# A four-layer graph network on one core: scores placed by stage, row sums on GpSimd, the last layer's arithmetic in steps

## What was changed

By stage, other tiles are scored by maximum: 4 more of 64 in each of stages 1 to 6, 24 more in stage 7, one fewer in stages 8 to 14 and 16 to 22, and there at other places. For layers 1 and 2, GpSimd adds up the 64 blocks of the sums' right side as they are written, so that one matmul of 64 columns takes the place of eight of 512, and its result is asked for four tiles earlier. In the last layer, the arithmetic that finishes a column is cut from two pieces into five, each placed behind one block of adj_f. In layer 0, each chunk comes in one transfer with one semaphore instead of two.

```diff
--- before.py
+++ after.py
@@ -40,7 +40,9 @@
 HIGH_BITS = -4096
 ACT_BLOCKS = (0, 3, 6)
 DVE_BLOCKS = (1, 2, 4, 5, 7)
+COLUMN_STEPS = ((3, 0), (3, 3), (4, 0), (4, 3), (6, 1))
 NORM_BOUND = 8.25
+MAX_TILES = (2, 5, 7, 10, 13, 15, 19, 21, 24, 26, 31, 34, 37, 40, 43, 46, 49, 52, 55, 58, 60, 61, 63)
 
 
 def build(nc, x, adj, ent, W0, a0, W1, a1, W2, a2, UT, out):
@@ -69,6 +71,16 @@
             return True
         if L == LAYERS - 1 and s == NS - 1:
             return u < 2
+        if L == 0 and s == NS - 1:
+            return u % 4 == 0
+        if L == 0 and u >= TS // 2:
+            return u % 2 == 0
+        if L > 0 and s == 0 and SB <= u < 5 * SB:
+            return u % 4 != 2
+        if L > 0 and s == 0 and u >= 5 * SB:
+            return u % 2 == 0
+        if L > 0 and 0 < s < NS - 1:
+            return u not in MAX_TILES
         return u % 8 not in (2, 5, 7)
 
     relus_to, maxes_to = [], []
@@ -103,7 +115,7 @@
     S1_AT0, R2_AT0 = (58, 59), (60, 61)
     S1_AT, R2_AT = (59, 60), (61, 62)
     LATE_R2_AT = (49, 51)
-    HSUM_FROM = 38
+    HSUM_AT = 40
     EMPTY_AT, EMPTY_AT_FIRST = (44, 45), (59, 60)
     COLUMNS_AT = 31
     LAST_TROW_AT = {33: 0, 35: 1, 36: 2}
@@ -133,7 +145,7 @@
                 if two_part(S):
                     if L > 0 and u in LAST_TROW_AT:
                         count_fill(("trow", L, NS - 1, LAST_TROW_AT[u]))
-                    if L > 0 and u == HSUM_FROM + SB - 1:
+                    if L > 0 and u == HSUM_AT:
                         count_fill(("hsum", L))
                     if u == late_parts_at(S):
                         count_fill(("parts", version(S)))
@@ -246,6 +258,7 @@
         half = sb("half", [P, SB], F32)
 
         x_aug = h_mem[:, :].rearrange("p (b f) -> p b f", f=F)
+        x_sum = wa_rows[:, 0, 0, :]
         acc_t = e_x[:, :, :].rearrange("p b f -> p (b f)")
         den_t = e_o[:, :, :].rearrange("p b f -> p (b f)")
 
@@ -310,7 +323,7 @@
         trow0_ps = sem("trow0_ps")
         trow0_done = sem("trow0_done")
         cleared = sem("cleared")
-        raw_in = [[sem(f"raw_in{i}_{h}") for h in range(2)] for i in range(SLOTS)]
+        raw_in = [sem(f"raw_in{i}") for i in range(SLOTS)]
         bytes_done = sem("bytes_done")
         stored = [sem(f"stored{i}") for i in range(SLOTS)]
         chunk_in = [sem(f"chunk_in{i}") for i in range(SLOTS)]
@@ -342,6 +355,8 @@
         st_done = sem("st_done")
         cols_done = sem("cols_done")
         aug_done = sem("aug_done")
+        aug_step = sem("aug_step")
+        x_summed = sem("x_summed")
         parts_done = sem("parts_done")
         adj_done = sem("adj_done")
         adj_done_a = sem("adj_done_a")
@@ -414,13 +429,10 @@
                 pool.wait_ge(pool_step, steps[0])
 
             def load(g):
-                for h in range(2):
-                    if before_of[g] is not None:
-                        pool.wait_ge(mask_done, SB * (before_of[g] + 1))
-                        pool.wait_ge(stored[slot_of[g]], 16 * fills_of[before_of[g]])
-                    blocks = slice(HALF * h, HALF * h + HALF)
-                    pool.dma_start(chunk(g)[:, blocks, :], adj_chunks[g // NS, g % NS, :, blocks, :])\
-                        .then_inc(raw_in[slot_of[g]][h], 16)
+                if before_of[g] is not None:
+                    pool.wait_ge(mask_done, SB * (before_of[g] + 1))
+                    pool.wait_ge(stored[slot_of[g]], 16 * fills_of[before_of[g]])
+                pool.dma_start(chunk(g), adj_chunks[g // NS, g % NS, :, :, :]).then_inc(raw_in[slot_of[g]], 16)
 
             pool.memset(ident[:, :], 0.0).then_inc(ident_step, 1)
             pool.memset(ones[:, :], 1.0).then_inc(consts_done, 1)
@@ -461,8 +473,24 @@
                 blocks = slice(SB * c, SB * c + SB)
                 pool.wait_ge(pv_done, KT * L - TS + SB * (c + 1))
                 pool.wait_ge(x_done, NS * (L - 1) + c + 1)
-                pool.memset(x_aug[:, blocks, F - 1:F], 1.0)
+                pool.memset(x_aug[:, blocks, F - 1:F], 1.0).then_inc(aug_step, 1)
                 pool.tensor_copy(x_aug[:, blocks, 0:F - 1], x_cur[:, blocks, 0:F - 1]).then_inc(aug_done, 1)
+                pool.wait_ge(aug_step, NS * (L - 1) + c + 1)
+                pool.wait_ge(aug_done, NS * (L - 1) + c + 1)
+                if L > 1 and c == 0:
+                    pool.wait_ge(sums_split, L)
+                for b in range(SB):
+                    block = x_aug[:, SB * c + b, :]
+                    if c == 0 and b == 0:
+                        last = pool.tensor_copy(x_sum, block)
+                    else:
+                        last = pool.tensor_tensor(x_sum, x_sum, block, ALU.add)
+                    if b < SB - 1:
+                        then(last)
+                if c == NS - 1:
+                    last.then_inc(x_summed, 1)
+                else:
+                    then(last)
 
             pool.wait_ge(ent_in, 16)
             for g in range(SLOTS):
@@ -811,7 +839,11 @@
             def split_sums(L):
                 hs = e_o[:, 1, :]
                 dve.wait_ge(fill_done, fill_no[("hsum", L)] + 1)
-                dve.tensor_reduce(hs, misc.rearrange("p (b f) -> p f b", b=SB), AX_X, ALU.add).then_inc(fill_copied, 1)
+                if L == 0:
+                    last = dve.tensor_reduce(hs, misc.rearrange("p (b f) -> p f b", b=SB), AX_X, ALU.add)
+                else:
+                    last = dve.tensor_copy(hs, misc[:, 0:F])
+                last.then_inc(fill_copied, 1)
                 dve.wait_ge(fill_copied, fill_no[("hsum", L)] + 1)
                 then(split_parts(hs, [sum_parts[:, i, :] for i in range(PARTS)], e_o[:, 0, :]))
                 then(dve.tensor_scalar(sum_rows[:, :], sum_parts[:, 0, :], sum_at[:, 0:1], None, ALU.mult))
@@ -921,7 +953,7 @@
                 g, h = m // 2, m % 2
                 part = slice(HALF * W * h, HALF * W * h + HALF * W)
                 words = chunk(g).rearrange("p b w -> p (b w)")[:, part].bitcast(I32)
-                dve.wait_ge(raw_in[slot_of[g]][h], 16 * fills_of[g])
+                dve.wait_ge(raw_in[slot_of[g]], 16 * fills_of[g])
                 dve.tensor_scalar(words, words, ONE_EACH, NO_EDGE_SHIFT, ALU.bitwise_xor, ALU.logical_shift_left)\
                    .then_inc(bytes_done, 1)
 
@@ -969,7 +1001,7 @@
                                 dve.wait_ge(st_done, S)
                                 split_t(L, slice(NB - SB, NB))
                                 columns(L, slice(NB - SB, NB)).then_inc(cols_done, 1)
-                            if u == HSUM_FROM + SB:
+                            if u == HSUM_AT + 2:
                                 split_sums(L)
                         if s == NS - 2 and L < LAYERS - 1 and u == COLUMNS_AT:
                             dve.wait_ge(st_done, S)
@@ -989,10 +1021,10 @@
             dve.sem_inc(parts_done, 1)
             S = NS * LAYERS
 
-            def from_bytes(g):
+            def from_bytes(g, blocks=DVE_BLOCKS):
                 at = 3 * CH + g
                 dve.wait_ge(chunk_in[slot_of[at]], 16 * fills_of[at])
-                for b in DVE_BLOCKS:
+                for b in blocks:
                     if g > 0:
                         dve.wait_ge(agg_step, SB * (g - 1) + b + 1)
                     dve.tensor_scalar(adj_f[:, b, :], chunk(at)[:, b, :], 0.0, None, ALU.is_le).then_inc(adj_done, 1)
@@ -1013,35 +1045,40 @@
 
             lin = [banks[:, 6 + i, 0:SB // 2 * FA].rearrange("p (b f) -> p b f", b=SB // 2) for i in range(2)]
 
-            def finish_columns(jc, k):
-                if k == 0:
+            def finish_columns(jc, i):
+                if i == 0:
                     dve.wait_ge(lin_ps_done, jc + 1)
                     dve.wait_ge(out_ready, jc)
-                    for i in range(2):
-                        part = slice(SB // 2 * i, SB // 2 * i + SB // 2)
-                        last = dve.reciprocal(e_small[:, 0, part], lin[i][:, :, F])
+                    for h in range(2):
+                        part = slice(SB // 2 * h, SB // 2 * h + SB // 2)
+                        last = dve.reciprocal(e_small[:, 0, part], lin[h][:, :, F])
                     then(last)
                     dve.tensor_scalar(e_small[:, 6, :], e_small[:, 0, :], 0.0, None, ALU.mult)
-                    for i in range(2):
-                        part = slice(SB // 2 * i, SB // 2 * i + SB // 2)
-                        last = dve.tensor_tensor(e_o[:, part, :], lin[i][:, :, 0:F],
+                if i == 1:
+                    for h in range(2):
+                        part = slice(SB // 2 * h, SB // 2 * h + SB // 2)
+                        last = dve.tensor_tensor(e_o[:, part, :], lin[h][:, :, 0:F],
                                                  e_small[:, 0, part].unsqueeze(2).to_broadcast([P, SB // 2, F]), ALU.mult)
                     then(last)
+                if i == 2:
                     dve.scalar_tensor_tensor(out=e_o[:, :, :], in0=e_o[:, :, :], scalar=0.0,
```

(27 more changed lines are left out.)

## The program it belongs to

```python
# layers 0 to 2 (layer 0 takes keys and values from a table of entities, and has another place for x)
e = leaky_relu((h @ a1)[:, None] + (h @ a2)[None, :])
e = where(adj > 0, e, very_negative)
x = layernorm(x + elu(softmax(e, axis=1) @ h))
# layer 3
a = adj.astype(x.dtype)
out = relu(einsum('ji,jd->id', a, x) @ U.T / a.sum(axis=0)[:, None])
x = layernorm(x + out)
```

## The kernel as it stood

| | |
|---|---|
| time, median of 3 runs | 3507.89 us (3507.72 to 3508.89) |
| the profiled execution's own time | 3505.11 us |
| its span | 3503.3 us |
| TensorE busy | 3293.2 us (94%) |
| VectorE busy | 3078.4 us (88%) |
| ScalarE busy | 3008.8 us (86%) |
| GpSimd busy | 282.7 us (8%) |
| one ReLU of a tile on ScalarE (L591) | 1117 ns, 946 of them |
| one maximum of a tile on VectorE (L841) | 1292 ns, 590 of them |
| one row maximum on VectorE (L765) | 1221 ns, 1536 of them |

### Profiler output for the unedited kernel

One profiled execution on the slowest core, in us unless ns is written; L12 is line 12 of the kernel. 1 busy time (PEld: TensorE's weight loads), 2 busy tenths in 40 slices (PEclk: granted clock), 3 DMA queues, 4 the chain that ended last, 5 costly groups with the idle time before them and its releaser, 6 DMA issues.

```text
span 3503.3 us, 86216 instructions
## 1 busy us (share of the span) xinstructions
PE 3293.2 (94%) x36868; PEld 1469.4 (42%) x36868; DVE 3078.4 (88%) x4890; ACT 3008.8 (86%) x3024; POOL 282.7 (8%) x286
## 2 busy tenths in 40 slices
PE   3899999999999999999999999989999999998997
PEld 2333333333333333344444443434444444445776
DVE  6988888888886889999999997999999999978887
ACT  1898888888888888999999999989999999987675
POOL 2001010010110000000000000000000000000332
PEclk8899999999999999999999999999999999999998
DMA  9998787887873111222222221112222222224662
GB/s 146 134 207 126 115 122 119 115 120 112 122 117 95 61 51 60 74 74 74 74 74 74 74 72 63 61 61 74 74 74 74 74 74 74 74 86 149 224 244 81
DMA packets 118080, 347.43 MB, mean 99 GB/s; under 512 B 15296, under 2 KB 84928, under 8 KB 84928
## 3 DMA queue, kind: packets, MB, share of 16 engines
q1 hardware_dynamic: 45984, 270.62, 21.1%
q0 software_dynamic: 67584, 67.12, 21.0%
q10 hardware_dynamic: 4128, 4.19, 0.6%
HBM read 474.02 MB, written 69.21 MB: 155 GB/s over the span
## 4 chain that ended last, share of the span: by engine, by line
PE 54%; ACT 19%; issue 16%; DVE 10%; POOL 0%; SPq 0%; DMA 0%; DVEq 0%; ACTq 0%; POOLq 0%
PE banks L1194 21%; ACT prob L602 13%; PE banks L1181 12%; PE banks L1293 7%; PE banks L1202 6%; PE banks L1169 4%; ACT banks L591 4%; DVE scrap L765 4%; DVE banks L841 3%; PE banks L1087 1%; ACT rows L514 1%; PE banks L1115 1%; PE banks L1156 1%; PE banks L1077 0%; PE banks L1142 0%
## 5 line engine op out<-in xcount | busy, mean ns | idle before, releaser
L765 DVE CUSTOM_DVE_ANT_0 scrap<-t_row,ring 128x1024 int8<-128x1024 f32 x1536 | 1814.9, 1221 | 8.6 <-ACT t_row L606 3.7
L1194 PE MATMUL banks<-prob,h_mem 128*64 128x512 f32 x6144 | 1622.5, 608 | 46.8 <-ACT prob L602 28.2
L602 ACT ACTIVATE prob<-banks,at_col 128x1024 f32<-128x1024 f32 x946 | 1051.1, 1112 | 176.6 <-PE banks L1181 170.9
L591 ACT ACTIVATE banks<-rows,tb_col 128x1024 f32<-128x1024 f32 x946 | 1056.8, 1117 | 11.3
L1181 PEld LDWEIGHTS banks<-big_diag,ring 128*64 128x64 fp8e4 x24576 | 764.1, 110 | 665.3 <-issue 418.4
L841 DVE SCALAR_TENSOR_TENSOR banks<-rows,nb_col 128x1024 f32<-128x1024 f32 x590 | 759.7, 1292 | 304.6 <-ACT prob L602 239.6
L1181 PE MATMUL banks<-big_diag,ring 128*64 128x128 bf16 x24576 | 973.1, 222 | 55.0 <-DVE banks L841 54.3
L602 ACT ACTIVATE prob<-banks,t_col 128x1024 f32<-128x1024 f32 x590 | 654.3, 1109 | 59.1 <-PE banks L1181 58.7
L1169 PEld LDWEIGHTS banks<-rows_sb,sel 3*128 3x128 bf16 x1892 | 88.8, 91 | 780.0 <-ACT banks L591 542.5
L1194 PEld LDWEIGHTS banks<-prob,h_mem 128*64 128x64 f32 x6144 | 307.6, 136 | 188.5 <-ACT prob L602 119.0
L1169 PE MATMUL banks<-rows_sb,sel 3*128 3x512 bf16 x1892 | 368.3, 386 | 5.2 <-ACT banks L591 4.2
(11 more groups left out here) (171 smaller groups left out, 945.0 us busy)
## 6 DMA issues: line engine op xcount, KB each, us to landing
ring<-mask_bytes SPq DMA_DIRECT2D x192, 1024.0 KB, 4.8
ring<-in_adj POOLq DMA_DIRECT2D x128, 512.0 KB, 12.4
mask_bytes<-ring SPq DMA_DIRECT2D x64, 1024.0 KB, 4.5
out_x<-x_cur SPq DMA_DIRECT2D x8, 256.0 KB, 3.8
prob<-in_L_gnn_a SPq DMA_DIRECT2D x6, 0.2 KB, 7.2
prob<-in_L_gnn_W SPq DMA_DIRECT2D x3, 16.0 KB, 7.2
h_mem<-in_L_gnn_entity_embs ACTq DMA_DIRECT2D x1, 0.2 KB, 13.4
x_cur<-in_x ACTq DMA_DIRECT2D x1, 0.2 KB, 24.2
```

The costliest lines, as they stand in the source:

```text
L591: act.activation(z(k), rows[:, S % 2, 0, :], ACT.Relu, bias=tb_col[:, lp, jb:jb + 1]).then_inc(relu_score, 1)
L602: act.activation(prob[:, k % PROBS, :], z(k), ACT.Exp, bias=shift[:, lp, jb:jb + 1]).then_inc(exp_done, 1)
L765: dve.tensor_tensor_reduce(scrap[:, no % 2, :], t_row[:, W * c:W * c + W], chunk(g)[:, b, :], 1.0, -3.0e38, ALU.subtract, ALU.max, part_ma ...
L1194: last = pe.matmul(banks[F * h:F * h + F, 6, :], x_aug[:, jb, :], prob[:, k % PROBS, BANK * h:BANK * h + BANK], start=fresh, stop=False, s ...
```

## On the chip

The edit hardly moved the run time (-0.38%).

The changed kernel takes 3493.6 us (median of six runs, 3492.6 to 3496.1) against 3507.9 before (3504.9 to 3508.9). The ratio is 0.9962, with a 95% interval of 0.9952 to 0.9973: faster by 0.4%, or 14.3 us, where 38 were forecast.

The account below looks back on a forecast made before the run. TensorE was taken to bound stages 1 to 6, with all three engines about 95% busy in the middle stages and TensorE's stops costing the last layer. The sum 3508 - 8 - 8 - 22 gave about 3470 us, range 3452 to 3489.

Parts of the forecast that it names:

- Last layer: Last layer: five steps under 0.8 us each cover TensorE's 3.2 us standstill per column, seven times, so 22 us saved.
- Stage 7: Stage 7: 24 more maxima save TensorE 9 us but give VectorE, 117 us busy of 158, 31 us more; nothing counted.
- the rate of today: Stage 7, tiles 6 to 63, where VectorE's row maxima fall: VectorE comes to about 2.5 us a tile, unchanged.
- Middle stages: Twelve middle stages: one maximum (1.29 us of VectorE) traded for a ReLU (1.12 us of ScalarE); nothing, give or take 8 us.
- All three engines are about 95% busy: Twelve middle stages: the ground given for counting no gain or loss there, give or take 8 us.
- Stages 1 to 6: First layer, TensorE setting the pace: 24 tiles turned from ReLU to maximum save about 9 us, of which 8 counted.
- The price of a tile: Two selector matmuls that a ReLU tile needs and a maximum tile does not: 0.39 us of TensorE a tile.
- First stages of layers 1 and 2: Fewer maxima among row maxima, eight wide sum matmuls less, an earlier sum: about 4 us each, 8 in all.
- The single transfer: Layer 0's chunks in one transfer: costs nothing, since chunks land well ahead of their use.
- The side forecast for a slower kernel: Whole kernel: stage 7 VectorE-bound (12 us more), middle stages paying ReLUs (13 us more), last-layer stall spread; about 3525 us, slower 0.04.
- its third part: Last layer, in the slower case: the five steps merely spread the stall; no separate size given.

## Review

### Why the prediction was right in direction and wrong in size

The kernel became 14.3 us faster where 38 were forecast. The gain is the last layer's: with its column arithmetic put back into two pieces alone, the kernel took 3515.4 us, 21.8 more than the changed one. The shortfall is the new placement of ReLU and maximum: with the placement of before put back alone the kernel took 3479.1 us, so the placement, forecast to save, costs 14.6 us. It is lost where the prediction put the price at nothing, in stage 7 (+10.9 us, about half of it with GpSimd's additions) and in layer 2's middle stages (+8.3). The move of the sums to GpSimd is worth about nothing in all: put back alone, the kernel took 3491.9 us.

- **Last layer, 22 us forecast, 19.9 found: right in place, and in size partly by luck.** The prediction took away the whole stop of 3.2 us behind each column's multiplies, seven times. By the trace TensorE went without a matmul for 2.7 us there, and this was halved and not removed: it now stops for 1.4 us a column, further on. That is 9.6 us over the layer. The other 10.5 us came from the clock, which the forecast left out: TensorE's busy time fell from 267.5 to 257.0 us with the same 1164 matmuls, while the granted clock rose from 0.92 to 0.98 over the layer (0.94 to 1.00 in its columns; 1.00 is 2.4 GHz throughout, less means that part of the stretch ran at 1.2). With the two pieces put back alone both returned: 268.3 us busy at 0.92. The stop that is left is a wait for GpSimd, whose 128x8 instruction, ahead of the fifth step, took 4.84 us where it stands beside eight of VectorE's conversions in a row, against 0.24 us at the end of the kernel. What a later fifth step would win, no run shows.

- **Stage 7, nothing forecast, +10.9 us found: the step that failed most.** The prediction said that VectorE's 31 us more would just fit, at about 2.5 us a tile, "the rate of today". It left out two things. VectorE cannot use its slack evenly: its maxima are asked for two tiles ahead and stand in program order among the row maxima. Even with the sums put back on TensorE the stage took 163.0 us, 5.5 more than before, with VectorE busy for only 146.4; TensorE's weight loads waited 47.4 us for the maxima there, against 13.6 before, and row maxima and maxima held 40% of the chain that ended last in the middle of the stage, against 9%. (That the order is the reason is read from these waits; no run changed the order alone.) And GpSimd's additions, listed in the change and not priced, slow VectorE's row maxima from 1.22 to 1.33 us. With the placement of before they cost stage 7 0.3 us; with the new one, 5.4, while VectorE's busy time rose by 4.6 (146.4 to 151.0).

- **Stage 15, not considered, +4.7 us.** Its tiles are placed as before. With the row sums back on TensorE alone it took 133.3 us again, and VectorE's busy time, 122.2 us, was back at 117.4. The Trainium skill, SBUF — State Buffer, section "Who interferes with whom", says that a VectorE instruction with two SBUF inputs contends with a GpSimd instruction that reads SBUF, and calls the port pair that they share an exclusive lock. The trace agrees: the row maximum reads t_row and the bytes, and beside it an addition takes 1.18 us, one to each of VectorE's instructions, against 0.33 us beside small ones. So it is GpSimd that waits out a whole instruction; VectorE loses 0.11 us on each.

- **Middle stages (9 to 14 and 17 to 22), nothing forecast: right for layer 1, +8.3 us for layer 2.** "All three engines are about 95% busy" was read from layer 1 and carried to layer 2. But layer 2's middle stages took 116.1 us before and layer 1's 117.4, with 109.4 us of VectorE's work against 111.8. With one maximum fewer both layers take 117.6, although VectorE's work still differs by 2.3 us: which points to VectorE as what held layer 1's stages before, so that a ReLU's price was hidden there. In layer 2 it is paid: with one more maximum, at tile 28, its stages took 116.68, so of the 1.5 us that each lost the ReLU is 0.9 and the other spacing the rest. Whether ScalarE or TensorE sets the pace there is not shown; before, they were busy for 112.8 and 112.6 of the 116.1 us, and a ReLU adds to both.

- **Stages 1 to 6, 8 us forecast, 2.4 found.** The price of a tile was about right: by tile 58 four tiles had saved 1.7 us of a stage, 0.44 each. But 1.6 of it was lost again before the exponential of tile 59, whose maximum stands on VectorE behind the preparing of the next stage. Moving this maximum to tile 58 gave 0.46 us a stage back; what takes the rest was not found.

- **First stages of layers 1 and 2, 8 us forecast, 14.4 found: direction right, size too small.** In stage 8 the move of the sums without the new placement gave 6.9 us (145.5 to 138.6), the placement without the move 5.0 (to 140.6), both 8.1; in stage 16 it was 5.0, 0.9 and 6.4. Fewer maxima, the same in both stages, are thus worth about 0.9 us; most of the 5.0 in stage 8 goes with the clock, which the forecast left out. With the new placement alone the granted clock there was 1.00 and not 0.95, and TensorE's busy time 128.0 us and not 133.0, while in stage 16 the clock was 0.99 either way.

- **The single transfer, nothing forecast: right, though not for the reason given.** With two transfers put back alone the kernel took 3494.5 us. The prediction had every chunk land well ahead of its use, but a whole chunk does make VectorE wait once, 10.4 us in stage 0. It costs stage 0 no more than 0.7 us, since VectorE is ahead there: with two transfers it stood 14.4 us for ScalarE.

The side forecast for a slower kernel (stage 7 bound by VectorE, the middle stages paying a ReLU) named two of the costs that came, at 12 and 13 us against 10.9 and 8.2 (half of the 10.9 only with GpSimd's additions, which it did not name); only its third part, a last layer that merely spreads its stall, did not come. The mistake was to hold these two for unlikely and to take 38 us as the likeliest.

### What to carry to other kernels

Give work to an engine by the stage's tightest stretch, not by its mean: an engine busy for 117 of 158 us did not have room for 31 more, and with no other change the stage grew by 5.5 us, VectorE's work standing in program order ahead of what others waited for. Price work moved to an idle engine by what it does to its neighbours too, and read each layer's balance by itself, since 2.4 us of VectorE work a stage decided whether a ReLU more was paid. A stop that lowers the granted clock costs more than itself: in the last layer the slower matmuls behind the stops were half of the gain. Long arithmetic between a buffer's refills is worth cutting into steps, and its last step has to stand late enough for the other engine's answer.

### What the runs showed of the hardware

GpSimd can be kept out for long by a row of VectorE instructions. In the last layer a 128x8 instruction of GpSimd took 4.83 us, as long as VectorE's eight conversions in a row beside it (start, length, engine, line):

```profile
3264.46 4.90 DVE L1030 TENSOR_SCALAR adj_f<-ring 128x1024 fp32r<-128x1024 int8 x8
3264.63 4.83 POOL L526 TENSOR_SCALAR e_small<-e_small 128x8 f32<-128x8 f32 x1 [39.35 <-DVE e_small L1069]
...
3269.54 0.20 POOL L527 TENSOR_TENSOR e_small<-e_small 128x8 f32<-128x8 f32 x1
```

It ended when VectorE ran out of blocks to convert, and the next one took 0.20 us. A row of conversions does not always hold it so long: in the kernel before a like instruction took 0.57 us in three columns, 3.0 in two and 9.00 in two, each time beside conversions in a row. What decides it is not shown. Shortest, median and longest in ns:

```profile
L503 POOL TENSOR_SCALAR e_small<-e_small x8: 198/1773/8997, 3257.3 to 3497.3; 128x8 f32<-128x8 f32 x8
```

The section of the Trainium skill named above says that VectorE in a mode that uses both port pairs holds the shared one for the whole instruction and the other engine blocks. Whether these conversions run in such a mode no trace shows; here the wait lasted over eight of them.

The granted clock fell during the stops of the last layer or right behind them. In the kernel before TensorE was without a matmul for 2.7 us ahead of 3320.42, and for 6.8 us from 3318.95 on the clock was 0.50, which is 1.2 GHz:

```profile
3318.95:3325.78 6.83, 5.36 (x13) 4.20 (x14) 6.80 (x10) 1.06 (x1) 4.43 (x4) 0.50 0.14 34
3325.78:3351.00 25.22, 25.22 (x113) 20.87 (x112) 22.05 (x34) 22.25 (x22) 4.30 (x3) 1.00 0.82 290
```

In the columns of the changed kernel, with stops of 1.4 us, it stayed at 1.00.

Stages in which GpSimd adds also vary from kernel to kernel with the same work: stage 15 took 136.4 to 139.4 us in the five kernels with the additions, and 133.3 in both without; stage 7 took 167.3 to 168.4 in the four that share its placement and its additions.
